# The edge loop of a graph network step, regrouped into waves of a pair of groups

## The edit

The loop goes by waves of one pair. In wave w TensorE makes layer 2 of pair w+1, layer 1 of pair w+2 and layer 0 of pair w+3, folds both groups of pair w-2, and sums pair w-1 in turn with the radial products of pair w. The layers and the sums have two PSUM halves each in place of one. ScalarE moves both sums of pair w-2 ahead of the layers, and copies the row numbers of a whole pair at once. GpSimd waits once for a pair: for products and sums of the pair two back and for the row numbers. The new lines, with what they stand among; the lines that go are in the functions above:

```diff
+PAIRS = GROUPS // 2
+AHEAD = 6
...
+FIRST_LAYERS = ((0, 0), (1, 0), (2, 0), (0, 1), (1, 1), (0, 2))
+assert len(FIRST_LAYERS) == AHEAD
+def layers_before(w):
+    return min(w * 3 + AHEAD, PAIRS * 3 - 1) if isinstance(w, int) else w * 3 + AHEAD
+def bank_of(n, q):
+    return n % 2 if isinstance(n, int) else 3 * q % 2
+def run(engine, wave):
+    for w in range(4):
+        wave(*divmod(w, 2))
+    with engine.Fori(2, LAST_I - 1) as i:
+        for q in range(2):
+            wave(i, q)
+    for w in range(PAIRS - 4, PAIRS + 2):
+        wave(*divmod(w, 2))
...
+    idx = sb("idx", [P, 2, 2 * G], u32)
     rbf_t = sb("rbf_t", [2 * R, 2, PAIRCOLS])
     hid = sb("hid", [P, 2, PAIRCOLS])
     r3 = sb("r3", [P, 2, PAIRCOLS])
     prod = sb("prod", [P, 2, G, 8, C])
     shot = sb("shot", [P, U, G, COMP, W])
     quarters = sb("quarters", [P, 2, F])
+    mlp_ps = ctx.enter_context(nc.psum_tensor("mlp_ps", [P, 2, PAIRCOLS], f32))
     radial_ps = ctx.enter_context(nc.psum_tensor("radial_ps", [P, 2, G, F], f32))
+    sum_ps = ctx.enter_context(nc.psum_tensor("sum_ps", [P, 2, F], f32))
     shared_ps = ctx.enter_context(nc.psum_tensor("shared_ps", [P, 512], f32))
+    folded_ps = shared_ps[:, 0:4 * W].rearrange("p (r h w) -> p r h w", r=2, h=2)
     onehot_ps = shared_ps[:, P:P + G * W].rearrange("p (t w) -> p t w", t=G)
     columns_ps = shared_ps[:, 2 * P:2 * P + W]
...
+                def load(p, ring):
+                    if not first(p, 4):
+                        sp.wait_ge(mlp_product, p * 3 - 6)
+                    sp.dma_start(rbf_t[:, ring, :], rbf[bass.ds(p, 1), :, :].rearrange("a r c -> r (a c)"))\
+                      .then_inc(rbf_loaded[ring], 16)
...
+                def stage(p, ring):
+                    nc.scalar.copy(idx[:, ring, :], src_all[:, bass.ds(p * (2 * G), 2 * G)]).then_inc(idx_staged, 1)
+                def hidden(n, bank, layer, pair=None, ring=None):
+                    act.wait_ge(mlp_product, n + 1)
+                    if layer == 2 and not first(pair, 2):
+                        act.wait_ge(radial_ready, pair * 2 - 2)
+                    o = hid[:, layer] if layer < 2 else r3[:, ring]
+                    nc.scalar.activation(o, mlp_ps[:, bank, :], ACT.Silu).then_inc(mlp_active, 1)
+                def move(g, ring):
+                    act.wait_ge(summed, g + 1 if ring or last_group(g) else g + 2)
                     if not first(g, 2):
                         act.wait_ge(folded, g - 1)
+                    nc.scalar.activation(quarters[:, ring, :], sum_ps[:, ring, :], ACT.Identity).then_inc(moved, 1)
+                def wave(i, q):
+                    w = i * 2 + q
+                    n = layers_before(w)
+                    if not first(w, 2):
+                        for r in range(2):
+                            if exists(w - 2, r):
+                                move((w - 2) * 2 + r, r)
+                    if to_come(w, 1):
+                        hidden(n, bank_of(n, q), 2, w + 1, (q + 1) % 2)
+                    if to_come(w, 2):
+                        hidden(n + 1, (3 * q + 1) % 2, 1)
+                    if not first(w) and to_come(w, 1):
+                        for r in range(2):
+                            act.wait_ge(gathered[(2 * q - 2 + r) % U],
+                                        earlier + ((i + 1) if q else i) * (16 * G))
+                        stage(w + 1, (q + 1) % 2)
+                    if to_come(w, 3):
+                        hidden(n + 2, 3 * q % 2, 0)
+                for p in range(2):
+                    stage(p, p)
+                for n, (layer, pair) in enumerate(FIRST_LAYERS):
+                    hidden(n, n % 2, layer, pair, pair % 2)
+                run(act, wave)
             @block.gpsimd
             def _(pool):
+                def gather(p, q):
+                    if not first(p, 2):
+                        pool.wait_ge(prod_ready, p * 2 - 2)
+                    if not first(p, 2):
+                        pool.wait_ge(summed, p * 2 - 2)
+                    pool.wait_ge(idx_staged, p + 1)
                     pool.sem_inc(gather_gate, 1)
+                    for r in range(2):
+                        if exists(p, r):
+                            for t in range(G):
+                                nc.gpsimd.indirect_dma_start(
+                                    out=xg[:, 2 * q + r, t, :], out_offset=None, in_=up_table[:, :],
+                                    in_offset=bass.IndirectOffsetOnAxis(
+                                        ap=idx[:, q, r * G + t:r * G + t + 1], axis=0))\
+                                  .then_inc(gathered[2 * q + r], 16)
+                for q in range(2):
+                    gather(q, q)
                 with pool.Fori(1, LAST_I) as i:
+                    for q in range(2):
+                        gather(i * 2 + q, q)
+                for q in range(2):
+                    gather(LAST_I * 2 + q, q)
             @block.vector
...
+                def products(g, b, round):
                     if not first(g, 2):
                         dve.wait_ge(summed, g - 1)
                     dve.wait_ge(radial_ready, g + 1)
+                    dve.wait_ge(gathered[b], earlier + round * (16 * G))
                     rad, rows, o = radial_ps[:, b % 2], xg[:, b], prod[:, b % 2]
                     vector_rows = rows[:, :, C:F].rearrange("p t (s c) -> p t s c", c=C)
                     nc.vector.tensor_tensor(
...
                         o[:, :, 5:8, :], rad[:, :, 3 * C:F].unsqueeze(2).broadcast_to([P, G, 3, C]),
                         vector_rows, ALU.mult).then_inc(prod_ready, 1)
+                def add(g, ring):
                     start = dve.value_load(start_row[0:1, bass.ds(g, 1)], min_val=0, max_val=N)
+                    dve.wait_ge(folded, g + 1 if ring or last_group(g) else g + 2)
                     if not first(g):
                         dve.wait_ge(added, g)
                     window = acc[:, :, bass.ds(start, W)]
+                    nc.vector.tensor_tensor(window, folded_ps[:, ring], window, ALU.add).then_inc(added, 1)
+                def wave(i, q):
+                    w = i * 2 + q
+                    for r in range(2):
+                        if not first(w) and exists(w - 1, r):
+                            products(w * 2 - 2 + r, (2 * q - 2 + r) % U, (i + 1) if q else i)
+                    for r in range(2):
+                        if not first(w, 2) and exists(w - 2, r):
+                            add((w - 2) * 2 + r, r)
+                    for r in range(2):
+                        if exists(w, r):
+                            onehots(w * 2 + r)
+                            harmonics(w * 2 + r, 2 * q + r)
                 nc.vector.tensor_copy(columns_ps, columns[:, :]).then_inc(columns_made, 1)
                 dve.wait_ge(sh_loaded, 16)
                 dve.wait_ge(columns_made, 1)
+                run(dve, wave)
...
+                def first_layer(n, bank, pair, ring, round):
+                    if not first(pair, 2):
+                        pe.wait_ge(rbf_loaded[ring], round * 16)
+                    if not first(n, 2):
+                        pe.wait_ge(mlp_active, n - 1)
+                    pe.sem_inc(tile_gate, 1)
+                    data = (rbf_first if first(pair, 2) else rbf_t)[:, ring, :]
+                    nc.tensor.matmul(mlp_ps[:, bank, :], m1d[:, :], data, start=True, stop=True).then_inc(mlp_product, 1)
+                def later_layer(n, bank, layer, active):
+                    pe.wait_ge(mlp_active, active)
+                    nc.tensor.matmul(mlp_ps[:, bank, :], wts[:, M2D + layer - 1, :], hid[:, layer - 1, :],
+                                     start=True, stop=True).then_inc(mlp_product, 1)
+                def radial(w, q, r):
+                    g = w * 2 + r
+                    if r == 0:
+                        pe.wait_ge(mlp_active, FIRST_LAYERS.index((2, 0)) + 1 if first(w) else layers_before(w - 1) + 1)
                     if not first(g, 2):
                         pe.wait_ge(prod_ready, g - 1)
                     pe.sem_inc(tile_gate, 1)
                     for n in range(2):
                         for c in range(2):
+                            last = nc.tensor.matmul(radial_ps[:, r, 2 * c + n, :],
                                                     r3[halves[c], q, r * SETCOLS + n * P:r * SETCOLS + (n + 1) * P], m4[halves[c], :],
                                                     start=True, stop=True)
                     last.then_inc(radial_ready, 1)
+                def segment_sum(g, b):
                     pe.wait_ge(prod_ready, g + 1)
+                    if not first(g, 2):
+                        pe.wait_ge(moved, g - 1 if b % 2 else g)
+                    pe.wait_ge(shot_made, g + 1)
+                    pe.sem_inc(tile_gate, 1)
                     for part in range(2):
                         for tile, harmonic, quarter in SCHEDULE[part]:
```

(117 more changed lines are left out.)

27 lines of the change are left out of this document (removed).

## The computation

```python
up0 = h0 @ W_up0
up1 = jnp.einsum('ncx,cd->ndx', h1, W_up1)
r = jax.nn.silu(edge_rbf @ M1)
r = jax.nn.silu(r @ M2)
r = jax.nn.silu(r @ M3)
tpw = (r @ M4).reshape(-1, 4, C)
x0, x1 = up0[snd], up1[snd]
m0e = tpw[:, 0] * x0 * sh0[:, None] + tpw[:, 3] * jnp.einsum('ecx,ex->ec', x1, sh1) * inv3
m1e = tpw[:, 1][:, :, None] * x0[:, :, None] * sh1[:, None, :] + tpw[:, 2][:, :, None] * x1 * sh0[:, None, None]
msg0 = jax.ops.segment_sum(m0e, rcv, num_segments=n)
msg1 = jax.ops.segment_sum(m1e, rcv, num_segments=n)
...
return jnp.concatenate([n0, n1.reshape(n, 3 * C)], -1)
```

## Baseline

| | us |
|---|---|
| median of 3 runs | 3044.99 |
| profiled execution | 3043.91 |
| its span | 3042.1 |
| TensorE matmuls busy | 2352.3 (77%) |
| GpSimd busy | 1553.2 (51%) |
| VectorE busy | 1529.6 (50%) |
| ScalarE busy | 635.2 (21%) |

### Profiler output for the unedited kernel

One profiled execution on the slowest core, in us unless ns is written; L12 is line 12 of the kernel. 1 busy time (PEld: TensorE's weight loads), 2 busy tenths in 40 slices (PEclk: granted clock), 3 DMA queues, 4 the chain that ended last, 5 costly groups with the idle time before them and its releaser, 6 DMA issues. The chain is left out here.

```text
span 3042.1 us, 58649 instructions
## 1 busy us (share of the span) xinstructions
PE 2352.3 (77%) x19773; PEld 1450.3 (48%) x19773; DVE 1529.6 (50%) x2769; ACT 635.2 (21%) x1659; POOL 1553.2 (51%) x1682
## 2 busy tenths in 40 slices
PE   6777777787777777777777777777777777787786
PEld 4444444444444444444444444444444444445474
DVE  3544445554555444544545455454545445445476
ACT  2111111111111111111111111111111111112157
POOL 4555555555555555555555555555555555555501
PEclk8887878878788787988878888788878878778796
DMA  7222222322222223222222322222223222222202
GB/s 282 80 75 76 82 76 77 106 77 79 77 80 78 78 81 98 80 81 77 81 79 79 100 80 79 80 79 79 81 77 102 81 75 80 79 80 77 76 1 85
DMA packets 99245, 256.35 MB, mean 84 GB/s; under 512 B 31202, under 2 KB 37692, under 8 KB 98588
## 3 DMA queue, kind: packets, MB, share of 16 engines
q0 software_dynamic: 78304, 211.78, 24.2%
q1 hardware_dynamic: 19340, 34.48, 3.5%
q10 hardware_dynamic: 1584, 9.86, 0.8%
HBM read 243.05 MB, written 12.95 MB: 84 GB/s over the span
## 5 line engine op out<-in xcount | busy, mean ns | idle before, releaser
L482 POOL DMA_INDIRECT xg<-up_table,idx x1612 | 1523.1, 945 | 1342.3 <-ACT idx L426 806.7
L604 PE MATMUL mlp_ps<-hid,wts 128*128 128x512 f32 x808 | 587.0, 814 | 445.5 <-ACT hid L436 283.7
L559 DVE TENSOR_TENSOR acc<-shared_ps,acc 128x64 f32 x403 | 90.6, 225 | 1361.9 <-PE shared_ps L651 1142.9
L637 PE MATMUL sum_ps<-prod,shot 128*32 128x128 f32 (+1 forms) x12896 | 718.0, 372 | 26.4 <-issue 20.5
L637 PEld LDWEIGHTS sum_ps<-prod,shot 128*32 128x32 f32 x12896 | 536.4, 133 | 96.2 <-issue 39.6
L444 ACT ACTIVATE quarters<-sum_ps 128x256 f32<-128x256 f32 x403 | 154.4, 383 | 1870.1 <-remote 1663.8
L618 PE MATMUL radial_ps<-m,r 64*128 64x256 f32 x3224 | 511.6, 423 | 29.6 <-issue 28.5
L618 PEld LDWEIGHTS radial_ps<-m,r 64*128 64x128 f32 x3224 | 301.6, 196 | 419.2 <-issue 399.2
L651 PEld LDWEIGHTS shared_ps<-fold,quarters 128*128 128x128 f32 x1612 | 289.7, 237 | 355.9 <-issue 353.5
L604 PEld LDWEIGHTS mlp_ps<-hid,wts 128*128 128x128 f32 x808 | 151.5, 234 | 598.5 <-ACT hid L436 347.3
L651 PE MATMUL shared_ps<-fold,quarters 128*128 128x32 f32 x1612 | 287.1, 308 | 132.8 <-ACT quarters L444 122.4
(11 more groups left out here) (108 smaller groups left out, 575.5 us busy)
## 6 DMA issues: line engine op xcount, KB each, us to landing
xg<-up_table,idx POOLq DMA_INDIRECT x1612
rbf_t<-in_rbf SPq DMA_DIRECT2D x200, 64.0 KB
xin<-in_x_pairs SPq DMA_DIRECT2D x10, 640.0 KB, 9.0
up_table<-up_out ACTq DMA_DIRECT2D x10, 640.0 KB, 7.9
x_all<-in_x_sets SPq DMA_DIRECT2D x4, 1600.0 KB
out<-res SPq DMA_DIRECT2D x48, 128.0 KB, 1.7
sh_all<-in_sh ACTq DMA_DIRECT2D x1, 3232.0 KB, 13.1
dst_i<-in_dst SPq DMA_DIRECT2D x1, 808.0 KB, 6.0
```

The costliest lines, as they stand in the source:

```text
L482: nc.gpsimd.indirect_dma_start(out=xg[:, b, t, :], out_offset=None, in_=up_table[:, :], in_offset=bass.IndirectOffsetOnAxis(ap=idx[:, b, t ...
L604: last = nc.tensor.matmul(mlp_ps[:, :], wts[:, M2D + n - 1, :], hid[:, n - 1, :], start=True, stop=True)
L637: last = nc.tensor.matmul(o, shot[:, b, tile, harmonic, :], terms, start=(tile, harmonic, quarter) in STARTS, stop=(tile, harmonic, quarte ...
```

## Forecast, written ahead of the run

The edge loop was to be bound by GpSimd's gathers, 10.0 us a pair, with TensorE at 9.3; at 11.3 us, 202 pairs make 2,283 us, plus 186 outside about 2,470 us. Range: 2,330 to 2,800 us for 8 in 10.

## Measured

Slower: a run takes 6.7% more time than it did.

The changed kernel takes 3242.59 us (median of 10 runs, 3231.38 to 3256.84); beside it the kernel before took 3043.12 us. The ratio is 1.0671, with a 95% interval of 1.0638 to 1.0705: slower by 6.7%. The profiled execution has a span of 3237.4 us.

What follows compares the result with a forecast made beforehand.

Steps and rivals of the forecast that it cites:

- TensorE's wait for ScalarE leaves the path: In the edge loop, TensorE stood 3.33 us while ScalarE moved a sum before the hidden layer; the change removes that wait.
- TensorE needs 9.3 us a pair when nothing holds it: TensorE's own work in the loop: twice 4.09 us and a first layer of 1.12 us make 9.3 us a pair.
- GpSimd's 10.0 us of gathers and TensorE's 9.3 us run side by side: In the loop, GpSimd's eight gathers a pair become the other floor, 10.0 us beside TensorE's 9.3; a pair put at 11.3 us.
- one stop in place of two costs GpSimd about 1 us: In GpSimd's gather loop, one stop a pair instead of two adds about 1 us to its 10.0 us of gathers.
- the way in which it would be slower: GpSimd's stop for the sum two pairs back ends 5 us after its gathers: 10 + 5 us, 3,210 us; slower: 0.11.
- 201.5 pairs of 14.15 us: Edge loop of the kernel before: 14.15 us a pair, 403 groups making some 2,856 us, with 186 us outside.
- 0.3 us of the 11.3: Part of the 11.3 us forecast for a pair, beyond GpSimd's 10.0 us of gathers and about 1 us of stop.

## Looking back

### Why the prediction was wrong

I forecast 2,470 us and 11.3 us a pair; the kernel took 3242.59 us and 15.18 us a pair, slower by 6.7%.

The main cause: beside GpSimd's gathers by row numbers, TensorE's sums by target node and its radial products end late (a sum was moved 4.79 us after its start beside four gathers, 1.42 us beside straight copies), and the change puts all eight gathers of a pair into one run of 10 us with a single pause, into which the first sum of a wave does not fall. That sum and the radial product behind it end only after the gathers, the second sum comes behind them, and GpSimd, which waits for the second sum, stands idle meanwhile: for 6.06 us in one wave, and for 5.3 us a pair on average (490.7 us of waits for sums and products in 92.25 pairs). With nothing changed but a stop ahead of each group's four gathers, so that GpSimd pauses for each sum, the kernel took 2887.81 us, 0.9535 (0.9498 to 0.9571) of the kernel before. With straight copies of the same bytes by GpSimd in place of the gathers, in twice as many transfers that kept it busy for 99% of the loop, it took 1953.54 us. With gathers that brought a quarter of each row it took 3270.40 us: the number of bytes is not the cause.

Point by point:

- The step that TensorE's wait for ScalarE leaves the path came true by its number: the idle time ahead of the later layers fell from 445.5 to 2.7 us. Its reason did not: the wait had come from sums that ended late, and time lost to them went elsewhere. The idle time ahead of the radial products rose from 29.6 to 466.2 us, GpSimd's from 1342.3 to 1548.3 us.
- The step that TensorE needs 9.3 us a pair when nothing holds it came true as well, and was on the safe side: with straight copies by SyncE in place of the gathers a pair took 8.36 us.
- The step that failed is the next one, that GpSimd's 10.0 us of gathers and TensorE's 9.3 us run side by side, so that a pair takes little more than the longer. I read the sum's time off its record, 1.30 us. In the trace of the kernel before, the sum that was recorded from 1513.17 to 1514.47 was moved by ScalarE at 1517.96, with 5.10 us of idle time ahead, which nothing else in its list explained. I took that as the order on ScalarE; it was a sum that ended late beside four gathers, 4.79 us from its start to its move. The profile's page says that ends of matmuls are modelled, and the trace had the start of what waited for them. In place of running side by side, the gathers and the products that end only after them add up, to 15.18 us a pair. The Trainium skill, in "Perfetto Trace Analysis", section "Summary: the profiler window per engine type", says that TensorE's reported window closes at an estimated end; the trace agrees, with 1.30 us recorded and 4.79 us to the move.
- The step that one stop in place of two costs GpSimd about 1 us was off by its size: the stop took 6.06 us in one wave. It cost what was left until the awaited sum's end, not a latency of its own: with a stop ahead of each group's gathers GpSimd had 0.73 us of idle time for a gather, with the single stop 0.95 us.
- I named the way in which it would be slower, a stop that ends 5 us after GpSimd has run out of gathers, 15 us a pair and 3,210 us, and gave a slower kernel a chance of 0.11. It is what came, though I had no reason at hand why the sum should end so late.
- Two small terms are loose: 201.5 pairs of 14.15 us are some 2,851 us and not 2,856, and 10.0 and 1 us make 11.0, so that 0.3 us of the 11.3 has no source. Neither bears on the miss.

The clock has a part in the distance to the forecast, though not in the loss against the kernel before: from 100 to 1500 us its granted clock was 0.83 and the changed kernel's is 0.82, while the forecast took TensorE's times from stretches at full clock. Four microseconds of the changed kernel (busy times of the engines, then TensorE's granted clock as a share of full speed, 1.00 for 2.4 GHz):

```profile
1510.00:1511.00 1.00, 0.20 (x1) 0.37 (x2) 0.35 (x1) 0.00 (x0) 0.83 (x1) 1.00 0.44 131
1511.00:1512.00 1.00, 0.64 (x2) 0.00 (x0) 0.00 (x0) 0.00 (x0) 0.87 (x1) 0.71 0.45 119
1512.00:1513.00 1.00, 0.87 (x3) 0.31 (x2) 0.00 (x0) 0.00 (x0) 0.08 (x1) 0.50 0.26 62
1513.00:1514.00 1.00, 0.86 (x4) 0.35 (x3) 0.00 (x0) 0.00 (x0) 0.00 (x0) 0.50 0.22 82
```

While TensorE stood with the held sum and radial its clock fell to the lower level, 1.2 GHz, so that the second sum, in the pause, took 2.36 us in place of 1.30. In the loop with straight copies the clock stayed at 1.00. The last two lines also show the hold outlasting GpSimd: its last gather closed at 1512.08, rows went on arriving at 62 and 82 GB/s, and the held sum's count went up at 1513.91.

### What to carry to other kernels

The time of a product on TensorE is read from when the next engine that waits for it starts, not from its record; where that lags, look at what another engine was doing in between. Before a pause of one engine is merged or moved, ask which work of the others ends only in it. Two engines that look as if they overlap can have floors that add; a run that keeps one engine's load and exchanges its kind of work (here a gather for straight copies) shows which.

### What the runs showed of the hardware

- A sum (32 recorded instructions on tiles of 128 rows by 32 columns, 1.30 us at full clock) took 4.79 us to its move beside four gathers and 1.42 us beside straight copies by GpSimd. Layers and folds ran on time beside the same gathers: the fold was added 0.14 us after its recorded end. The radial product (8 recorded instructions on tiles of 64 rows by 128 columns, 1.14 us at full clock) is held too: with both radials of a wave put ahead of its sums, one ended 4.76 us after its start, where it takes 1.16 us beside straight copies by SyncE.
- A gather of 128 rows keeps GpSimd busy for 945 ns, with 0.30 us before the next, whether a row brings 1 KB or 256 bytes (943 ns); a straight transfer of 128 rows takes it 0.54 us, whole rows or halves.
- What a gather and the held products share was not found. It is not the loading of code: the changed kernel's two instruction queues moved 23 packets in the whole execution. The Trainium skill, in "SBUF — State Buffer", section "SBUF: two separate sides", says that on the engines' side of SBUF only the port pair that VectorE and GpSimd share causes contention, and that TensorE never waits on anyone there. The straight copies agree with that, at 99% busy for GpSimd; the gathers held the sum all the same, 4.79 us against 1.42 us, whether at SBUF or elsewhere. As a rule for when a product ends, the measurement decides.
